# One burst of small matmuls a turn instead of two, V's product opening o's banks, and a new order of the setup

**Profile.** The page is one execution under the profiler, slowest core; times in us unless marked ns, Lnnn a source line. Parts: engine busy times, 40 slices in busy tenths (PEclk is TensorE's granted clock), DMA queues, the critical chain, the costliest instruction groups (busy, mean ns, idle before and its releaser), DMA issues.

```text
span 170.2 us, 6468 instructions
## 1 busy us (share of the span) xinstructions
PE 163.6 (96%) x2348; PEld 125.0 (73%) x2348; DVE 91.1 (54%) x212; ACT 48.5 (28%) x96; POOL 86.7 (51%) x194
## 2 busy tenths in 40 slices
PE   5889999999999999999999999999999999999992
PEld 5669467678786878687868886877778687868761
DVE  4195975899770846263636645563666180617010
ACT  3142426244230602240223024220503060214021
POOL 4410477764675648475737674756454053608200
PEclk9999999999999999999999999999999999999998
DMA  4799942119550594077309531953394059006406
GB/s 141 252 329 321 282 177 85 33 60 331 190 192 27 168 322 145 23 208 293 131 15 294 209 137 70 285 178 116 123 311 161 31 155 337 2 0 250 123 9 242
DMA packets 16614, 28.75 MB, mean 169 GB/s; under 512 B 3862, under 2 KB 3990, under 8 KB 16598
## 3 DMA queue, kind: packets, MB, share of 16 engines
q1 hardware_dynamic: 14294, 23.31, 41.8%
q0 software_dynamic: 2304, 5.25, 9.1%
HBM read 18.85 MB, written 9.70 MB: 168 GB/s over the span
## 4 chain that ended last, share of the span: by engine, by line
PE 91%; DMA 3%; DVE 1%; SPq 1%; issue 1%; ACT 1%; POOL 0%; DVEq 0%
PE o_ps L751 65%; PE y_ps L751 12%; PE z_ps L751 8%; DMA wb_sb<-in_L_cond_W_base_dram 3%; PE p_ps L751 3%; PE y_ps L764 1%; SPq L231 1%; PE y_ps L811 1%; DVE g L552 0%; PE p_ps L853 0%; DVE b_by L546 0%; ACT o_sb L486 0%; PE p_ps L824 0%; PE z_ps L811 0%; PE p_ps L811 0%
## 5 line engine op out<-in xcount | busy, mean ns | idle before, releaser
L751 PE MATMUL o_ps<-g,yy 128*128 128x512 f32 x384 | 92.1, 395 | 0.0
L751 PEld LDWEIGHTS o_ps<-g,yy 128*128 128x128 f32 x384 | 70.8, 188 | 16.1 <-issue 0.8
L339 POOL COPY u_sel<-u_tab 128x64 f32 x128 | 32.3, 258 | 41.3 <-PE z_ps L751 31.5
L318 POOL DMA_INDIRECT w_all<-in_L_cond_weights_dram,w_rows x32 | 31.8, 994 | 9.6 <-issue 9.6
L631 DVE COPY y_all<-y_ps 128x512 f32<-128x512 f32 x32 | 20.6, 686 | 15.0 <-PE y_ps L751 14.9
L673 DVE COPY o_sb<-o_ps 128x512 f32<-128x512 f32 x15 | 9.7, 687 | 34.5 <-PE o_ps L751 34.5
L426 ACT ACTIVATE yy<-y_all 128x512 fp32r<-128x512 f32 x32 | 19.7, 632 | 16.5 <-DVE y_all L631 16.1
L638 DVE TENSOR_TENSOR yy<-y_all,yy 128x512 fp32r<-128x512 f32 x32 | 21.2, 701 | 3.0 <-ACT yy L426 2.7
L327 POOL DMA_INDIRECT v_sel<-v_table,v_rows x16 | 17.5, 1094 | 6.2 <-issue 6.2
L445 ACT ACTIVATE o_sb<-o_ps 128x512 f32<-128x512 f32 x16 | 8.7, 595 | 37.9 <-PE o_ps L751 37.9
L751 PE MATMUL y_ps<-p_now,x_raw 64*64 64x64 f32 x1024 | 18.6, 221 | 0.0
(11 more groups left out here) (115 smaller groups left out, 104.5 us busy)
## 6 DMA issues: line engine op xcount, KB each, us to landing
x_raw<-in_x_dram SPq DMA_DIRECT2D x16, 512.0 KB, 4.7
out_dram<-o_sb SPq DMA_DIRECT2D x14, 512.0 KB, 5.4
w_sb<-in_L_cond_W_dram SPq DMA_DIRECT2D x4, 256.0 KB, 3.6
wb_sb<-in_L_cond_W_base_dram SPq DMA_DIRECT2D x4, 256.0 KB, 7.1
wp_sb<-in_L_cond_Wp_dram SPq DMA_DIRECT2D x2, 512.0 KB, 6.3
wt_sb<-in_L_cond_Wt_dram SPq DMA_DIRECT2D x1, 1024.0 KB, 8.9
v_table<-v_tab SPq DMA_DIRECT2D x1, 1024.0 KB, 5.7
out_dram<-o_sb SPq DMA_DIRECT2D x4, 256.0 KB, 2.3
```

Source lines behind the costliest of these rows:

```text
L318: pool.indirect_dma_start(out=w3_all[:, j, :], out_offset=None, in_=w3_flat, in_offset=bass.IndirectOffsetOnAxis(ap=w3_rows[:, j:j + 1], a ...
L339: nc.gpsimd.tensor_copy(u_sel[u][:, :, b, RANK * part:RANK * part + RANK], u_tab[:, :, bass.ds(e, 1), :].rearrange("p k a r -> p k (a r)") ...
L751: return nc.tensor.matmul(dst, lhsT, rhs, start=start, stop=stop)
```

**Old kernel.**

| what | value |
|---|---|
| median of 3 runs | 172.38 us (172.04 to 172.76) |
| the profiled execution's own time | 172.37 us |
| span in its profile | 170.2 us |
| TensorE matmul busy | 163.6 us (96%) |
| VectorE busy | 91.1 us (54%) |
| GpSimd busy | 86.7 us (51%) |
| ScalarE busy | 48.5 us (28%) |
| granted TensorE clock | 0.997 of full |
| share of TensorE in the chain of waits that ended last | 91% |

**Task.**

```python
x = x + (x @ W_base.T + (x @ Wt.T @ A[i0].T @ B[i0].T @ Wp.T) * s0[i0])   # L0, i0 < 4
x = x + (x @ W1.T + x @ A1[i1].T @ B1[i1].T * s1[i1])                     # L1, i1 < 8
x = x + einsum('bct,bcd->bdt', x, w2[i2])                                 # L2, mixes tokens
x = x + einsum('bct,bcd->bdt', x, w3[i3])                                 # L3, mixes tokens
```

**Modification.**

- `y_ps` gets four banks; `z_ps` and `p_ps` go away. Tokens use half of `y_ps`'s bank 1, z uses `o_ps[0]` before V opens it (`y_ps` bank 0 in turns 0 and 7).
- `y_all` and `u_sel` get four buffers each.
- In turns 1 to 6 TensorE does in one burst: tokens of the next turn, z of all four pairs, y of the next turn's four pairs, V with `start` set in all four o banks; then o of the four pairs. Turn 0 has two bursts, and turn 7 has z, o of pair 0, V, o of the rest.
- ScalarE and VectorE copy o of a pair as soon as its own matmuls are done, between the splits of the next turn's y.
- x of a turn is loaded in the order of pairs 2 and 3, then 0 and 1; the second load of turn 1 comes behind the store of V's table, the first ahead of it.
- Setup: W1 is loaded and transposed in column blocks, W_base's first two blocks between them; the ids are loaded once as a row by ScalarE's queue and spread over the partitions with a matmul; the warming transposes are 12 and 3 instead of 16; the third step of G01 (`g01_step(2)`) comes before `vu` instead of behind `v0g1`; y of turn 0's pairs 0 and 1 comes ahead of the fourth step; VectorE scales b1 and places w2 earlier.

The core of the diff:

```diff
-            for c in range(KC):
-                sp.dma_start(w1_sb[:, c, :], w1_rows[:, c, :]).then_inc(w1_in[c], 16)
-            for k in range(2):
-                load_wb(k)
+            for k in range(KC):
+                sp.dma_start(w1_sb[:, k, :, :], w1_rows[:, k, :, :]).then_inc(w1_in[k], 16)
+                if k < 2:
+                    load_wb(k)
...
             sp.wait_ge(setup_act, ACT_DONE["v1"])
             sp.dma_start(v_table[EF * RANK:, :], v1[:, :]).then_inc(table_out, 16)
-            sp.wait_ge(setup_dve, DVE_DONE["v_3"])
+            load(1, 0)
+            sp.wait_ge(setup_dve, DVE_DONE["v_0"])
             sp.dma_start(v_table[0:EF * RANK, :].rearrange("(g p) d -> p g d", p=PART), v_tab[:, :, :]).then_inc(table_out, 16)
-            load(1, 0)
             load(1, 1)
-            load(2, 0)
+            for h in (1, 0):
+                load(2, h)
+            store(0, 0)
...
             pe.wait_ge(ident_set, 1)
-            keep_warm(16)
-            for c in range(KC):
-                pe.wait_ge(w1_plus, c + 1)
-                for k in range(KC):
+            keep_warm(12)
+            def flip_w1(k):
+
+                pe.wait_ge(w1_plus, k + 1)
+                for c in range(KC):
                     last = nc.tensor.transpose(bank_of(f"g1_{k}")[:, PART * c:PART * c + PART],
-                                               w1_sb[:, c, PART * k:PART * k + PART], ident[:, :])
-                    if c == KC - 1:
-                        last.then_inc(setup_ps, 1)
+                                               w1_sb[:, k, c, :], ident[:, :])
+                last.then_inc(setup_ps, 1)
+
+            flip_w1(0)
+            keep_warm(3)
+            g01_high()
+            flip_w1(1)
             g01_step(0)
+            pe.wait_ge(ids_f_set, 2)
+            mm(y_ps[:, 3, 0:4 * BATCH], ones_row[:, :], ids_f[:, :, :].rearrange("p n b -> p (n b)"),
+               True, True).then_inc(ids_spread, 1)
+            flip_w1(2)
             g01_step(1)
+            pe.wait_ge(ids_set, 1)
+            flip_w1(3)
...
+            def turn(i, ready=None):
+                token_mix(i + 1)
+                place_ready(i)
+                for h in range(2):
+                    pe.wait_ge(x_in[h], 16 * (i + 2))
+                pe.wait_ge(o_set, 2 * i - 1)
+                reduce(o_ps[0], 0)
+                reduce(o_ps[0], 1, lambda: pe.wait_ge(p_set, i + 2)).then_inc(z_done, 1)
                 mix(1)
-                if not last:
-                    token_mix(i + 1)
-                apply(i, 0, first=first)
-                apply(i, 1)
-                reduce_ready(i, 1)
-                if not last:
-                    mix_ready(i + 1, 0)
-                reduce(1)
-                if last:
-
-                    def v_ready():
-                        bank_free(i, QUAD - 1)
-                        close_ready(i, 1)
-
-                    apply(i, 2, v_ready)
-                    close(last=True)
-                    apply(i, 3, behind_v=True)
-                else:
-                    mix(0)
-                    apply(i, 2)
-                    apply(i, 3, lambda: close_ready(i, 1))
-                    close()
+                mix(0)
+                v_ready(i)
+                add_v(0)
+                for u in range(QUAD):
+                    apply(i, u, behind_v=True, ready=ready if u == QUAD - 1 else None)
```

More of the change, by code:

```diff
@@ L64, in build @@
         owner = sb("owner", [PART, E1])
-        ids = sb("ids", [PART, 3, BATCH], I32)
-        code_ids = sb("code_ids", [1, 3, BATCH], I32)
+        ids = sb("ids", [PART, 4, BATCH], I32)
+        ids_row = sb("ids_row", [1, 4, BATCH], I32)
+        ids_f = sb("ids_f", [1, 4, BATCH], F32R)
+        ones_row = sb("ones_row", [1, PART], F32R)
+        one = sb("one", [1, PART])
         code_part = sb("code_part", [1, 3, BATCH], I32)
@@ L84, in build @@
         first = ExitStack()
-        w1_sb = sb("w1_sb", [PART, KC, D], of=first)
+        w1_sb = sb("w1_sb", [PART, KC, KC, PART], of=first)
         wp_sb = sb("wp_sb", [PART, KC, D], of=first)
@@ L206, in y_of, with y_count @@
         def y_of(u):
-            return y_ps[:, :, D // 2 * (u % 2):D // 2 * (u % 2) + D // 2].rearrange("p b (k t) -> p b k t", k=KC)
+            at = D // 2 * (u % 2)
+            return y_ps[:, u // 2 * 2:u // 2 * 2 + 2, at:at + D // 2].rearrange("p b (k t) -> p b k t", k=KC)
+        p_bank = y_ps[:, 1, 0:QUAD * SEQ]
+        def y_count(i, u):
+            return u + 1 if isinstance(i, int) and i == 0 else QUAD * i + (u + 2) % QUAD + 1
         def z_rows(u, b):
@@ L258, in store_last @@
             def store_last(u):
-                if u == 1:
+                if u % 2 == 1 and u < QUAD - 1:
                     sp.wait_ge(o_set_dve, 2 * (QUADS - 1) + 1)
@@ L276, in _, with turn @@
             sp.dma_start(v_table[EF * RANK:, :], v1[:, :]).then_inc(table_out, 16)
-            sp.wait_ge(setup_dve, DVE_DONE["v_3"])
+            load(1, 0)
+            sp.wait_ge(setup_dve, DVE_DONE["v_0"])
             sp.dma_start(v_table[0:EF * RANK, :].rearrange("(g p) d -> p g d", p=PART), v_tab[:, :, :]).then_inc(table_out, 16)
-            load(1, 0)
             load(1, 1)
-            load(2, 0)
[L283 to L287, removed]
+            for h in (1, 0):
+                load(2, h)
+            store(0, 0)
+            def turn(i, more=True):
+                store(i - 1, 1)
+                if more:
+                    for h in (1, 0):
+                        load(i + 2, h)
+                store(i, 0)
             with sp.Fori(1, QUADS - 2) as i:
                 turn(i)
-            turn(QUADS - 2, 1)
-            turn(QUADS - 1, 0)
+            turn(QUADS - 2, more=False)
+            store(QUADS - 2, 1)
             for u in range(QUAD):
@@ L376, in _ @@
                     wait(pool, w3_more, 16 * W3_TURN * i)
[L377 to L383, removed]
+                    gather_w3(range(first, first + W3_TURN))
+            pool.wait_ge(z_done, 1)
+            place_u(1, 0)
+            pool.wait_ge(y_done, QUAD)
+            pool.wait_ge(table_out, 32)
+            pool.wait_ge(v_rows_set, 4)
+            fetch_v(0)
+            pool.wait_ge(z_done, 2)
+            place_u(1, 1)
+            pool.wait_ge(y_done, 2 * QUAD)
+            gather_turn(0)
+            fetch_v(1)
+            for i in range(1, QUADS - 1):
+                pool.wait_ge(z_done, i + 2)
+                place_u(i + 1, 0)
+                fetch_v(i + 1)
+                gather_turn(i)
+                place_u(i + 1, 1)
         @block.scalar
         def _(act):
+            for n, t in enumerate((e0_ids, e1_ids, e2_ids, e3_ids)):
+                act.dma_start(ids_row[:, n, :], t.partition_broadcast(1)).then_inc(ids_in, 16)
             def read(name, dst, src):
@@ L431, in copy_p, with copy_half_z, copy_z, copy_out @@
                 wait(act, y_done, QUAD * i)
-                nc.scalar.activation(p_now[:, :, :], p_ps[:, 0:QUAD * SEQ].rearrange("p (n d) -> p n d", d=SEQ),
+                nc.scalar.activation(p_now[:, :, :], p_bank.rearrange("p (n d) -> p n d", d=SEQ),
                                      ACT.Copy).then_inc(p_set, 1)
[L435 to L442, removed]
+            def copy_half_z(h):
+                act.wait_ge(z_done, h + 1)
+                nc.scalar.activation(z[:, h, :], y_ps[:, 0, SEQ * h:SEQ * h + SEQ], ACT.Copy).then_inc(z_set, 1)
+            def copy_z(i, bank):
+                act.wait_ge(z_done, i + 2)
+                act.wait_ge(v_done, 2 * QUAD * i)
+                nc.scalar.activation(z[:, :, :], bank[:, 0:2 * SEQ].rearrange("p (h t) -> p h t", h=2),
+                                     ACT.Copy).then_inc(z_set, 1)
+            def copy_out(i, u, by=None):
+                if by is None:
+                    act.wait_ge(o_done, QUAD * i + u + 1)
+                else:
+                    act.wait_ge(v_done, by)
                 wait(act, o_out[u // 2], 16 * i)
                 nc.scalar.activation(o_sb[:, u, :], o_ps[u][:, :], ACT.Copy).then_inc(o_set, 1)
[L447 to L457, removed]
+            def turn(i, more=True):
+                if more:
+                    copy_p(i + 1)
+                high_y(i, 3)
+                copy_z(i, o_ps[0] if more else y_ps[:, 0, :])
+                if more:
+                    high_y(i + 1, 0)
+                    copy_out(i, 0)
+                    high_y(i + 1, 1)
+                    copy_out(i, 2)
+                    high_y(i + 1, 2)
             copy_p(0)
@@ L465, in read_g01 @@
                 read(f"g01_{k}", g01[:, 0, k, :], bank_of(f"g01_{k}"))
+            high_y(0, 0)
             for k in range(2):
                 read_g01(k)
-            high_y(0, 0)
-            read_g01(2)
             high_y(0, 1)
-            read_g01(3)
-            turn(0, first=True)
+            for k in range(2, KC):
+                read_g01(k)
+            copy_half_z(0)
+            copy_p(1)
```

(151 more changed lines are left out.)

161 lines of the change are left out of this document (76 added, 85 removed), and 2 rows, old and new, of the table ORDER.

**Predicted.** TensorE was taken to set the time, busy 163.6 of 170.2 us, so only a shorter sequence or earlier start counts. Sum: 172.4 - 1.3 - 1.5 + 0.3 = 169.9 us, range 167.6 to 172.4.

**Outcome.** Run time went down by 1.5%.

The new kernel takes 169.89 us, median of 6 runs (169.50 to 170.08), against 172.39 us of the kernel before (171.99 to 172.76). The ratio is 0.9849, 95% interval 0.9833 to 0.9864: 1.5% faster. In the profiles the span went from 170.2 to 168.1 us, which is 2.1 of the 2.5 us. What shortened that part is open.

A forecast was written before the change was run, and what follows sets the result against it.

The forecast's parts named there:

- The burst: TensorE's o blocks: six or seven breaks of 0.20 us each go away, 1.3 us less.
- The setup: W1 in column blocks: first g1 product some 2.5 us earlier, 1.5 us of it surviving to turn 0.
- Turn 0: Turn 1's x, queued behind the 1 MB store of V's table: up to 0.5 us lost, +0.3 in the sum.
- the waits which the single burst could add: In the turns: z's copy covered by 2.2 us, o's last copy by 3.8 us, y's copies by 11 us.
- The strongest way to the slower side: Setup and turn 1: slow column-block loads, late x, 2 us each, 174.5 us; slower by over 0.5% had chance 0.11.

**Why the prediction came true in its sum, and where its terms did not.**

The forecast was 169.9 us and 169.89 were measured. That the two agree so closely is luck. Two terms were off by more than 1 us, one each way, and 0.4 of the 2.5 us that were gained lie outside the profile's span, in a part that the forecast did not count. Inside the span TensorE ended 2.05 us earlier: 1.2 us by the setup and 2.6 us by turns 1 to 6, less 1.8 us for a new wait in turn 0; turns 0 and 7 gave the little that is left.

- **The burst (forecast -1.3 us, measured about -2.6): right in its mechanism, sized at half.** This is the main cause of the faster time. One burst of small matmuls a turn instead of two takes a turn from 16.24 to 15.82 us in TensorE's timeline, 2.6 us over the six turns that have it. The forecast counted what a break costs in o's blocks, 0.20 us; the traces show 0.22 a turn there. It left out the small groups, which are cheaper in the new order too: z 1.03 instead of 1.16 us, y 2.03 instead of 2.08, V 1.04 instead of 1.09. Cutting the burst in two again in five turns, by moving the tokens alone, made a turn longer by 0.24 us, 0.23 of it in o. So the count of breaks is shown to be the cause of about 0.24 of the 0.42 us. The other 0.18 us is read from the groups' prices, and no run separates the joining of z and of y from V's new place and the four y banks. That kernel took 172.75 us, more than the breaks explain: three of its four executions lost 1.6 to 2.6 us more than the profiled one, for an open reason.
- **The setup (forecast -1.5 us, traces -1.2 us): right in its mechanism, and near in size.** The first product was forecast 2.5 us earlier and came 2.7 us earlier; W1's first column block and W_base's first block are now the first two loads. What came back was the 12 transposes (1.2 us) and the ids' matmul (0.3 us) that now stand between the products. With the row blocks put back alone the first product started at 8.82 us, as before, and the kernel took 170.97 us, 1.0 us more than the new one measured again (169.93 us). Its turns began at 38.74 us against 38.44 before. So the column blocks are what gains in the setup, and no gain of the rest of its new order can be seen. The size is good to about half a microsecond only: the start of turn 0 lay between 36.7 and 38.2 us in six profiles with the new setup.
- **Turn 0 (forecast +0.3 us for a late x; measured +1.1 and +1.8 us in two profiles, for V): this is the step that failed.** The forecast said that the waits which the single burst could add look covered, and listed z, o and y, and for turn 0 only x. V was left out. In the kernel before, turn 0's V was used at 53.60 us, behind all of o; now it opens the last pair's bank, and TensorE was ready to use it at 50.86 us, 2.7 us earlier. At the same time the table that it is fetched from is stored 1.5 us later (38.41 against 36.88 us), and turn 2's x is loaded while the fetch is under way: its second fetch took 6.3 us, where with that x held back it took 4.0. The x that the forecast feared was there in time.
- **The strongest way to the slower side** (the column blocks load slowly, x comes late, 174.5 us) did not happen. A time like it did come from another side: with V of turn 0 added later, or turn 2's x held back, turn 1's V was late by 2 and 3.9 us, TensorE's clock fell to half, and the kernel took 174.4 us in the one case and up to 175.7 us in the other.

What the wait costs in the end is less plain than its 1.78 us. In the new kernel turn 1's V, fetched by GpSimd behind four gathers, landed only 0.7 us before it was needed, so a TensorE that comes 1.8 us sooner would wait about 1.1 us for it, an estimate from these two numbers. With V of turn 0 added later that V was late in the profile and all four executions took 174.0 us or more; with turn 2's x held back two executions took 169.4 and 169.6 us, the others 173.7 and 175.7. With turn 2's x held back and turn 1's V fetched ahead of two of the gathers, the wait was 0.2 us in the profile and TensorE ended 1.4 us earlier than in the new kernel. The best executions took 168.4 and 168.5 us, where the new kernel's best took 169.5, but the median is only 0.8 us less, with overlapping intervals. So part of the loss is shown to be V's path; its full size stays open.

The Trainium skill's page "DMA: Bandwidth & Descriptors", section "Issuing engines are not separate DMA queues", states that transfers started by different engines run on the same 16 DMA engines and interleave. The runs agree: V's fetch, started by GpSimd, took 6.3 us beside SyncE's loads of x and 4.0 us without them.

**What to carry to other kernels.**

Where TensorE never waits, the order of its groups still has a price (here 0.42 us a turn of 16.24 us): take it from the starts of neighbouring groups in the timeline, for the small groups as well as for the large blocks. Whoever moves an operand's first use earlier has to walk the way of that operand back through every engine and queue (here DVE, the table's store, GpSimd's order and the shared transfers), not only that of the operands which look late. And a wait that is removed may only have kept the next one off: look one stage further, at what the engine behind it would then run into. Last, compare a measured time with the span of its profile: here 0.4 of 2.5 us lay outside it, where no row of the trace can explain it.

**What the runs showed of the hardware that was not expected.**

- TensorE's clock fell after waits of a few microseconds in the middle of dense work. In the kernel with V of turn 0 added later, TensorE had two gaps of 1.15 and 1.95 us, with 1.4 us of small matmuls between them. The granted clock was 0.63 from 61 to 63 us and 0.50, which is 1.2 GHz, from 63 to 67 us, though TensorE was busy again from 62.1 us; it was back at 1.00 by 69 us. With turn 2's x held back it stood idle from 59.7 to 63.5 us in one profile, with the same effect: 0.81 from 61 to 63 us, 0.50 from 63 to 69 us, and 0.98 from 69 to 71 us. The single wait of 1.78 us in the new kernel left the clock at 1.00.
- The drop costs more than the wait did: in the first of these kernels the next o block took 13.09 instead of 11.11 us and V 1.95 instead of 1.04 us, 2.9 us together, behind a wait of 1.95 us.
- The Trainium skill's page "TensorE: Matmul & The Clock Gate", section "Loop structure matters more than you think", says that a loop in which each matmul waits long for a transfer lets the clock drop to half. These two kernels agree, with a clock of 0.50 behind a wait in one place.
- One kernel can have both kinds of execution. With turn 2's x held back two took 169.4 and 169.6 us at a mean clock of 1.00, and two took 173.7 and 175.7 us at 0.99 and 0.98.
- Small matmuls can pay for a change of kind too, not only the large ones: z costs 0.13 us less a turn when its two groups of 32 records are joined.
